# A token tower on one core: three batches of 256-row expert tiles, schedules made during the mixer, four gather buffers, the down-projection ahead of the ranking

### Which function is being tuned?

```python
h = pe[x]                                          # (8, 2048, 128)
h = h + mixer(layernorm(h), W_up, conv, Wq, Wk, Wv, gates, skip, W_down)
xf = layernorm(h).reshape(n, d)                    # n = 16384
probs = softmax(xf @ Wr.T + br)                    # over 8 experts
top2_prob, top2_idx = top_k(probs, 2)
comb = zeros((n, e)).at[arange(n)[:, None], top2_idx].add(top2_prob)
hid = gelu(einsum('nd,edh->enh', xf, W1) + b1)     # 256 wide
o = einsum('enh,ehd->end', hid, W2) + b2
h = h + einsum('ne,end->nd', comb, o)
```

### What does the change do?

1. Tiles have 256 rows (TR), three batches take the chunks 0 to 5, 6 to 11 and 12 to 15 (CUTS 0, 6, 12, 16), with 56, 56 and 40 tiles: 152 in all. The loops over tiles and over combination steps are written out; before, they were hardware loops.
2. The schedules of the first two batches are made inside the mixer, in parts, in the steps 15 to 18 and 27 to 30. They are worked out with one tile on each partition, `schedule_T`, and SP turns them into a row by way of DRAM (`turn_schedule`: three DMAs). The padding of those batches is stored in SP's steps 16 and 28. Expert numbers and rows are then read into registers four tiles at a time.
3. The tiles of the first batch stand directly behind the mixer's last steps. The last three steps are ranked in pieces between the tiles, in the iterations 1 to 22 of the tile loop; the tokens' slots are moved in the iterations 24 to 35 (`move_slots`), and ScalarE changes its function table to the exponential and back at iteration 18.
4. `pick_w1` moves from ScalarE to VectorE, as a copy. `pick_w2` is gone: the contraction and the bias read W2 and b2 in `w2_all`, at an address that is computed from a register.
5. There are four buffers (AHEAD) of loaded tiles, of W1, of fetched rows and of h1; a load or a fetch may run four ahead. Both turned tiles in work share bank 0, half each; expansions go to banks 1 to 4, contractions to 6 and 7.
6. GpSimd no longer copies lists of indices: the gathers take them straight from `ids_T` and `out_slots`, and `cut_slots` is gone.
7. While tiles run, a step is combined at every fifth tile from tile 68 on (COMBINE), ahead of `keep_tile`: 17 steps (BESIDE). The other 15 come after the last tile.
8. On TensorE, `project_down` stands ahead of `rank` in each step of the mixer.

```diff
...
-    TR = 4 * P
+    TR = 2 * P
...
+    CUTS = (0, 3 * NC // 8, 3 * NC // 4, NC)
+    NB = len(CUTS) - 1
+    PER_CHUNK = TOP * B * L // TR
+    BT = [PER_CHUNK * (CUTS[b + 1] - CUTS[b]) + NE for b in range(NB)]
+    T0 = [sum(BT[:b]) for b in range(NB)]
+    NT = sum(BT)
...
+    AHEAD = 4
+    COMBINE = T0[1] + 12
+    BESIDE = (NT - 1 - COMBINE) // 5 + 1
...
+        def experts(engine, first, n):
+
+            _, values = nc.values_load_multi_w_load_instructions(schedule_row[0:1, 1, first:first + n], engines=[engine], min_val=0, max_val=NE - 1)
+            return dict(zip(range(first, first + n), values))
...
+            def pad_regions(b):
+                sp.wait_ge(pad_rows_ready, b + 1)
+                for e in range(0, NE, AHEAD):
+                    _, rows = nc.values_load_multi_w_load_instructions(pad_row[0:1, b, e:e + AHEAD], engines=[mybir.EngineType.SP], min_val=0, max_val=SLOT_ROWS - TR)
+                    for row in rows:
+                        sp.dma_start(slot_in[bass.ds(row, TR), :].rearrange("(p r) d -> p r d", r=RPT),
+                                     zero_rows[:, :].unsqueeze(1).broadcast_to([P, RPT, D])).then_inc(pads_out, 16)
...
+            def turn_schedule(b):
+
+                sp.wait_ge(schedule_ready, b + 1)
+                for j in range(2):
+                    sp.dma_start(schedule_dram[j, T0[b]:T0[b] + BT[b]].unsqueeze(1), schedule_T[0:BT[b], b, j:j + 1]).then_inc(schedule_out, 16)
+                sp.wait_ge(schedule_out, 32 * (b + 1))
+                sp.dma_start(schedule_row[0:1, :, T0[b]:T0[b] + BT[b]], schedule_dram[:, T0[b]:T0[b] + BT[b]].unsqueeze(0)).then_inc(schedule_in, 16)
...
+                for b in range(NB - 1):
+                    if st.n == 2 * CUTS[b + 1] + 4:
+                        pad_regions(b)
+                    if st.n == 2 * CUTS[b + 1] + 7:
+                        turn_schedule(b)
...
+            def load_tiles(first, between=None):
+
+                _, rows = nc.values_load_multi_w_load_instructions(schedule_row[0:1, 0, first:first + AHEAD], engines=[mybir.EngineType.SP], min_val=0, max_val=SLOT_ROWS - TR)
+                for i, row in enumerate(rows):
+                    if first:
+                        wait(sp, tile_T, 1, tile(first + i - AHEAD), 1)
+                    sp.dma_start(tile_rows[i][:, :, :], slot_in[bass.ds(row, TR), :].rearrange("(p r) d -> p r d", r=RPT)).then_inc(tile_rows_in[i], 16)
+                    if between is not None:
+                        between(first + i)
...
-                wait(sp, combined, 1, st.before, 1)
+                wait(sp, combined, 1, st.before.before, 1)
...
+            load_tiles(0)
+            store_h1(LAST)
+            for first in range(AHEAD, PEELED + 2 * AHEAD, AHEAD):
+                load_tiles(first)
+            pad_regions(NB - 1)
+            for g in range(2):
+                wait_dma(sp, h1_stored, Step(NC - 1, g))
+            load_tiles(PEELED + 2 * AHEAD)
+            turn_schedule(NB - 1)
...
+            for first in range(PEELED + 3 * AHEAD, NT, AHEAD):
...
+                load_tiles(first, beside)
...
+                if pv.exists:
+                    project_down(pv, False)
                 if ppp.exists:
                     rank(ppp)
-                if pv.exists:
-                    project_down(pv, False)
...
+                if ppp.exists and ends_batch(ppp):
+                    pe_.wait_ge(total_kept, batch_of(ppp) + 1)
...
+                    T.matmul(bank[1 + t.g + 2 * k][:, 0:TR], w1_now[t.n % AHEAD][:, k * P:(k + 1) * P], tile_xT[t.g][:, :], start=True, stop=True).then_inc(hidden_out, 1)
...
+            def contract(t, e):
...
-                                        w2_now[t.g][:, k, :], start=k == 0, stop=k == FK - 1)
+                                        w2_all[:, bass.ds(e, 1), k * D:(k + 1) * D].rearrange("p o n -> p (o n)"), start=k == 0, stop=k == FK - 1)
...
+            for i in range(NT):
...
+                expand(tile(i))
+                if i % AHEAD == 0:
+                    e = {i - 1: e[i - 1]} if i else {}
+                    e.update(experts(mybir.EngineType.PE, i, AHEAD))
+                if i + 1 < NT:
+                    turn_tile(tile(i + 1))
+                if i:
+                    contract(tile(i - 1), e[i - 1])
+                if i == 1:
...
+            def sum_heads(st, b, between=None):
...
+                    between()
                 wait(dve, inter_scaled, G, st, b + 1)
...
+            def schedule(b, part):
...
+                sum_heads(st, 3, lambda: parts(st))
...
-                V.tensor_copy(tile_xT[t.g][:, :], bank[0][:, :]).then_inc(tile_T_kept, 1)
...
+                V.tensor_copy(tile_xT[t.g][:, :], bank[0][:, t.g * TR:(t.g + 1) * TR]).then_inc(tile_T_kept, 1)
...
+            def pick_w1(t, e):
+                wait(dve, gelu_done, FK, t.before.before, FK)
+                V.tensor_copy(w1_now[t.n % AHEAD][:, :], w1_all[:, bass.ds(e, 1), :].rearrange("p o n -> p (o n)")).then_inc(w1_picked, 1)
...
+            def bias_expert(t, e):
...
+                V.tensor_tensor(tile_out[t.g][:, :, :], bank[6 + t.g][:, 0:TR].rearrange("p (r d) -> p r d", r=RPT),
+                                w2_all[:, bass.ds(e, 1), FK * D:(FK + 1) * D].broadcast_to([P, RPT, D]), ALU.add).then_inc(expert_biased, 1)
...
+            def move_slots(b, part):
+                lo, hi = 2 * CUTS[b] * TOP * G, 2 * CUTS[b + 1] * TOP * G
...
+                if part == 0:
+                    V.tensor_tensor(beyond[:, 0:n, :], slots.unsqueeze(2).broadcast_to([P, n, NE]), region_f[:, b:b + 1, :].broadcast_to([P, n, NE]), ALU.is_ge).then_inc(out_slots_steps, 1)
...
+            dve.wait_ge(schedule_in, 16 * (NB - 1))
+            e = experts(mybir.EngineType.DVE, 0, AHEAD)
+            pick_w1(tile(0), e[0])
+            pick_w1(tile(1), e[1])
+            keep_tile(tile(0))
+            for i in range(NT):
...
+                    e.update(experts(mybir.EngineType.DVE, i + AHEAD, AHEAD))
+                if i >= COMBINE and (i - COMBINE) % 5 == 0:
+                    combine(tile((i - COMBINE) // 5))
+                if i + 1 < NT:
+                    keep_tile(tile(i + 1))
+                if i + 2 < NT:
+                    pick_w1(tile(i + 2), e[i + 2])
+                if i:
+                    bias_expert(tile(i - 1), e[i - 1])
+                if i == 1:
...
+                if PEELED <= i < PEELED + 4 * NB:
+                    move_slots(*divmod(i - PEELED, 4))
+            bias_expert(tile(NT - 1), e[NT - 1])
+            for n in range(BESIDE, NSTEP):
+                combine(tile(n))
...
+                    A.activation(hidden[t.g][:, k, :], bank[1 + t.g + 2 * k][:, 0:TR], ACT.Gelu,
+                                 bias=w1_now[t.n % AHEAD][:, FH + k:FH + k + 1]).then_inc(gelu_done, 1)
...
+            for i in range(NT):
+                bend(tile(i))
+                if i:
+                    store_tile(tile(i - 1))
...
+                if i == 18:
+                    A.preload_act_table_set("natural_log_exp_and_others")
+                    exp_top(LAST.prev)
+                    exp_top(LAST)
+                    A.preload_act_table_set("gelu_and_others")
...
-                wait_apart(pool, (schedule_ready, 1), (slots_cut, st.n + 1), *used)
+                wait(pool, combined, 1, st.before.before, 1)
...
-                    Q.indirect_dma_start(out=expert_rows[st.g][:, j, :], out_offset=None, in_=slot_out[0:rows, :],
-                                         in_offset=bass.IndirectOffsetOnAxis(ap=slot_idx[st.g][:, j:j + 1], axis=0)).then_inc(expert_rows_in[st.g], 16)
...
+                    Q.indirect_dma_start(out=expert_rows[st.n % AHEAD][:, j, :], out_offset=None, in_=slot_out[0:rows, :],
+                                         in_offset=bass.IndirectOffsetOnAxis(ap=out_slots[:, st.n, j:j + 1], axis=0)).then_inc(expert_rows_in[st.n % AHEAD], 16)
+
+            for b in range(NB):
+                for g in range(2):
+                    wait_dma(pool, tile_stored, Step((T0[b] + BT[b]) // 2 - 1, g))
+                pool.wait_ge(slots_at, b + 1)
+                rows = (T0[b] + BT[b]) * TR
+                for n in range(2 * CUTS[b], 2 * CUTS[b + 1]):
+                    fetch(Step(n // 2, n % 2), rows)
```

More of the change, by code:

```diff
@@ L524, in _ @@
[L524 to L534 removed]
+                wait_dma(sp, scattered, Step(CUTS[2] - 1, g), TOP * G)
@@ L571, in _, with beside @@
-            store_out(LAST.prev)
-            store_out(LAST)
+            load_tiles(0)
[7 more added lines that the diff above has]
+            turn_schedule(NB - 1)
+            def beside(i):
+                n, at = divmod(i - COMBINE + 8, 5)
+                if at == 0 and 0 <= n < BESIDE:
+                    load_h1(tile(n))
+                n, at = divmod(i - COMBINE - 6, 5)
+                if at == 0 and n >= 0:
+                    store_out(tile(n))
@@ L573, in _ @@
+            for n in range(stored, NSTEP):
```

(16 more changed lines are left out.)

625 lines of the change are left out of this document (257 added, 368 removed).

### What does the profiler show before the change?

How to read it: one execution, slowest core, us unless ns; L and a number is a source line. 1 busy time by engine, 2 the same in 40 slices (tenths; PEclk the granted TensorE clock), 3 DMA queues, 4 the chain that set the end, 5 groups by cost and what they waited for, 6 DMA issues and landing times. The chain is left out here.

```text
span 1910.5 us, 34208 instructions
## 1 busy us (share of the span) xinstructions
PE 1495.8 (78%) x10371; PEld 1183.9 (62%) x10371; DVE 1303.4 (68%) x4076; ACT 841.7 (44%) x2062; POOL 950.4 (50%) x945
## 2 busy tenths in 40 slices
PE   2498898989889999898989899897299998894000
PEld 1377767777777767777677777776267776563000
DVE  4278888888888888898888888887633334443222
ACT  1354455545554455544655455542045554442000
POOL 1322465455554555555655555545500007776776
PEclk8699999999998999899999998998599999998555
DMA  3522223332233322333233322341234346665333
GB/s 88 167 83 98 106 99 110 109 128 95 95 119 115 111 94 101 104 127 110 98 109 113 126 94 95 120 133 49 83 118 134 132 147 194 202 207 157 96 107 88
DMA packets 128077, 222.65 MB, mean 117 GB/s; under 512 B 20895, under 2 KB 84677, under 8 KB 123845
## 3 DMA queue, kind: packets, MB, share of 16 engines
q1 hardware_dynamic: 85509, 123.93, 18.9%
q0 software_dynamic: 30912, 76.07, 14.0%
q10 hardware_dynamic: 11520, 20.98, 2.9%
HBM read 160.29 MB, written 60.61 MB: 116 GB/s over the span
## 5 line engine op out<-in xcount | busy, mean ns | idle before, releaser
L1636 POOL DMA_INDIRECT expert_rows<-slot_out,slot_idx x256 | 245.5, 959 | 275.8 <-issue 274.6
L1581 POOL TENSOR_SCALAR_AFFINE_SELECT decay<-decay 128x2048 f32<-128x2048 f32 x64 | 126.8, 2001 | 425.2 <-DMA decay<-stab_dram 425.2
L1593 POOL DMA_INDIRECT slot_in<-xn,slot_i x256 | 274.9, 1074 | 99.0 <-issue 74.1
L1422 ACT ACTIVATE decay<-decay,cols 128x128 f32<-128x128 f32 x1024 | 308.2, 387 | 21.6 <-POOL decay L1581 21.6
L722 PE MATMUL bank<-v,decay 128*128 128x132 f32 x2048 | 278.9, 283 | 7.9 <-DVE decay L985 7.9
L722 PEld LDWEIGHTS bank<-v,decay 128*128 128x128 f32 x2048 | 250.7, 192 | 14.9 <-DVE decay L985 11.6
L859 PE MATMUL bank<-tile_xT,w_now 128*128 128x512 f32 x320 | 165.6, 643 | 23.2 <-DVE tile_xT L1275 22.5
L985 DVE TENSOR_TENSOR decay<-bank,decay 128x512 f32<-128x512 f32 x256 | 160.5, 682 | 19.9 <-PE bank L695 13.5
L867 PE MATMUL bank<-w_now,hidden 128*128 128x128 f32 x1280 | 156.4, 276 | 0.0
L1556 POOL DMA_INDIRECT x_rows<-table_x,x_idx x132 | 127.7, 968 | 56.7 <-issue 55.0
L1556 POOL DMA_INDIRECT po_rows<-table_po,po_idx x128 | 125.6, 982 | 57.1 <-issue 55.6
(11 more groups left out here) (186 smaller groups left out, 2777.9 us busy)
## 6 DMA issues: line engine op xcount, KB each, us to landing
decay<-stab_dram SPq DMA_DIRECT2D x32, 2048.0 KB, 7.1
tile_rows<-slot_in SPq DMA_DIRECT2D x80, 256.0 KB
slot_out<-tile_out ACTq DMA_DIRECT2D x80, 256.0 KB
h<-h_sb SPq DMA_DIRECT2D x32, 256.0 KB, 2.7
h_again<-h SPq DMA_DIRECT2D x32, 256.0 KB
out<-out_rows SPq DMA_DIRECT2D x32, 256.0 KB, 2.9
slot_in<-xn,slot_i POOLq DMA_INDIRECT x256, 2.2
expert_rows<-slot_out,slot_idx POOLq DMA_INDIRECT x256
```

Source lines behind the costliest of these rows:

```text
L1422: last = A.activation(e, e, ACT.Exp, bias=cols[st.g][:, 0, b * NH + h:b * NH + h + 1])
L1581: Q.affine_select(out=m, in_=m, compare_op=ALU.is_ge, fill=MASKED, base=0, pattern=[[0, GH // 2], [1, L]], channel_multiplier=-1).then_inc ...
L1593: Q.indirect_dma_start(out=slot_in[:, :], out_offset=bass.IndirectOffsetOnAxis(ap=slot_i[st.g][:, j:j + 1], axis=0), in_=xn[st.g][:, j % G ...
L1636: Q.indirect_dma_start(out=expert_rows[st.g][:, j, :], out_offset=None, in_=slot_out[0:rows, :], in_offset=bass.IndirectOffsetOnAxis(ap=sl ...
```

### What were the times without the change?

| what | value |
|---|---|
| three runs, device us | median 1909.72 (1902.98 to 1915.86) |
| the profiled execution, its own time | 1912.62 us |
| its span | 1910.5 us, 34208 instructions |
| PE busy | 1495.8 us, 78% |
| PEld busy | 1183.9 us, 62% |
| DVE busy | 1303.4 us, 68% |
| ACT busy | 841.7 us, 44% |
| POOL busy | 950.4 us, 50% |

### What was expected?

256 gathers were taken to set the end, started by the chain before them. First tile 1325, ranking 20, tiles 350.3 and 2 gave 1697.3; gathers and tail made 1818.4, 92.1 under 1910.5: median 1817, range 1772 to 1868.

### What happened to the run time?

Change in run time: -3.6%.

The changed kernel takes 1842.81 us (median of four runs, 1840.19 to 1849.67), the kernel before 1910.4 in runs beside it: a ratio of 0.9639, 95% interval 0.9601 to 0.9677. Predicted were 1817 and a gain of 92 us; it gained 68, inside the range. The profiled execution took 1843.65 us with a span of 1841.9, so the forecast's span of 1818.4 came out 23.5 us longer.

A forecast was written before the change was run, and what follows sets the result against it.

The forecast's parts named there:

- the schedule's parts: In eight mixer steps, some five small VectorE instructions put into a 0.94 us wait, plus totals matmuls in two: 4 us.
- Mixer: Down-projection ahead of ranking removes VectorE's two waits, 24.5 us, less 4 for schedule parts: -20, bounds +8 and -43.6.
- The paragraph on the shared port: VectorE/GpSimd port: by the skill's rule each w1 copy would hold a gather, giving 1841; the forecast assumed none held.
- First tile: Tiles straight behind the mixer: tile 0 at 1345.0 instead of 1389.9, -44.9 us; with the mixer's 20, at 1325.
- Ranking among tiles: Ranking, table changes and padding stores moved among the first batch's tiles add 20 us, bounds 5 and 40.
- Tiles: Tiles of 256 rows: 1.97 us of TensorE work plus 0.13 for keeping the turned tile and register addresses, 2.1 us each.
- rival C: Register addresses in the contraction cost 0.69 us once (1907) or for each half of w2 (2012, slower); chance 0.12.
- Combines: Combining at every fifth tile costs TensorE some 1.8 us each, 0.37 a tile, from tile 68; bounds 0 and 0.5.
- the last 11 steps of gathers: After the tiles, from combine 17, 11 steps of gathers take 112.2 us, then 6.6 of tail.
- A: Gathers alone set the end: tiles take 2.0 us, ranking 10, gathers start about 1449 and run free: 1781; chance 0.16.
- B: VectorE's w1 copies each hold a GpSimd gather for 0.43 us beside tiles, 24 us more: 1841; chance 0.12.
- D: Mixer: the down-projection's new order wins nothing, as another wait ends there; 20 us more, 1837; chance 0.15.

The follow-up runs named there:

- e1: Changed kernel with only TensorE's order undone, ranking ahead of the down-projection again: 1875.51 us, ratio 0.9797 to the kernel before.
- e2: Changed kernel with the schedule's parts in the second head's sum instead of the last one's: 1832.63 us, ratio 0.957 to the kernel before.
- e9: Changed kernel with only VectorE's expert-number reads spread, one per iteration; TensorE still reads four every fourth tile: 1848.5 us, ratio 0.9695 to the kernel before.
- e8: Changed kernel with e2, e3, combines moved off register reads, four finished-tile buffers, and VectorE reading one number per tile: 1818.39 us, ratio 0.9516 to the kernel before.
- e3: Changed kernel with ScalarE copying W2 into two buffers again and TensorE reading no register: 1843.43 us, ratio 0.9629 to the kernel before.
- e11: As e8, but VectorE copies W2 too, and ScalarE and TensorE read no numbers: 1801.56 us, ratio 0.9395 to the kernel before.
- e6: Changed kernel with gathers waiting for the combine two steps before instead of four: 1870.04 us, ratio 0.9743 to the kernel before.

### Why was the prediction right, and where it was not?

The sign, the way in which the gain comes about and the place of the end were right; the span forecast was 23.5 us short, in three terms: the schedule's parts in the mixer, the mean tile, and the combines. No run undoes the early schedules, the third batch or the size of the tiles; what these gave is read from the trace alone, and e1 tests the order on TensorE.

*Mixer: forecast -20, measured -11.3.* The last residual sum ends 11.3 us earlier; in the other profiles with this mixer it was between 2.4 and 14.1, so the miss is real and its size rough. The order was worth about what the forecast took: the waits for the scores and the down-projection went (24.5 forecast), and e1 gives 14 to 24 us by the trace and 29 to 32 by the times. The term that was mis-sized is the schedule's parts, taken at 4 us, "some five small instructions, put into that same wait of 0.94 us". With the padding's steps they cost 20.1 (17.5 to 27.8 in the other profiles with them in that place). Most of it is not their work (5.7 us in e2) but their place: the last head's sum is where GpSimd masks, and VectorE's instruction is held until the mask ends. In the worst step, two of them in a row cost 3.6 us, and the step is 5.7 us longer: TensorE's granted clock was 0.92 in it and its busy time 36.87 instead of 34.67 us. The paragraph on the shared port looked at VectorE's copies holding the gathers; the same port in the other direction, in the mixer, was not looked for.

*First tile.* Of the 47.2 us between the residual sum and the first tile, 45.0 are gone. 2.28 us behind the residual sum were forecast, 2.12 came: reads 1.23, two copies 0.50 together (0.86 forecast), and the copy of the tile 0.42.

*Ranking among tiles: forecast 20, measured 20.3*, as 36 tiles took 97.9 us where 27 of 1.98 and 9 of 2.68 make 77.6.

*Tiles: forecast 2.1 us, measured 2.16, but for another reason.* Of the 0.13 taken "for all", none is in keeping the turned tile, and none in forming addresses within a contraction. All of it, 0.18, is four register reads in every fourth tile. TensorE's reads alone cause it (e9), ScalarE's alone too (e8); VectorE's were seen only together with ScalarE's (e3), and where no engine reads four numbers it is gone (e11). In size it is rival C's 0.69 us, paid once in four tiles; but it is the reading and not the address, as the tiles between, whose W2 has an address in a register, take 1.98 us like those of e11, whose W2 is copied.

*Combines: forecast 0.37 us a tile, measured 0.45* (2.61 less 2.16 over 84 tiles). Alone, a combine opens a gap of 1.22 us and costs 1.5 (3.37 + 2.08 less two tiles of 1.98), less than the 1.8 forecast. At tiles 68, 88, 108 and 128 it stands behind VectorE's register reads, and that tile and the next take 2.9 to 4.3 us over their usual 4.66. At tile 108 TensorE then ran close to the lower of its two levels, 1.2 GHz: the granted clock is 0.53 from 1607 to 1614, and 1.00 from 1602 to 1607. The length of the stop does not settle this: tile 88's was longer, 2.29 us against 1.89, and the clock stayed at 1.00 (1553 to 1560). This interaction of combines and reads was not in the sum.

Together 8.6 us of mixer and first tile (1333.56 instead of 1325) and 14.3 of tiles (386.6 instead of 372.3). What lies behind them was right, and by the way that was forecast: combine 17 sets off the last 11 steps of gathers, which take 111.2 us (112.2 forecast). From the last tile's end to the span's end it is 121.7 us, 121.1 forecast, and e6 confirms the two steps that the buffers are worth.

*Rivals.* A: the mean tile was 2.16 and the first gather came at 1480.79, so no. B: 51 gathers had a whole copy of W1 beside them and took 0.947 us (median), the median of all 256; so no. The rule of the prediction's paragraph (the Trainium skill, SBUF — State Buffer, "Who interferes with whom"), read as a price on these copies, did not hold here; that a copy ran in a two-port mode no row shows. C: out by the tiles of 1.98 us. D: out by e1.

### What carries over to other kernels?

Before small VectorE instructions are put into an idle piece of VectorE, look at what GpSimd does in that piece: a tiny instruction on SBUF operands lasted as long as the mask beside it, 1.98 us instead of 0.16, and moving the same instructions some 5 us ahead in the step won it back. Register reads are not in an engine's busy time but are idle time that nothing ends; where several engines read in the same iteration, one can hide the others, and taking one away shows nothing (e3, e9) until the last is gone (e11). Lumps that are free alone should not fall on the same iteration.

### What did the runs show of the hardware that was not expected?

VectorE's copy of 258 columns of W1 from SBUF took 0.288 us (median of 152), the copy of 256 columns from PSUM 0.42; the estimate for the former had been 0.43. Four register reads cost VectorE 1.2 to 1.5 us, ScalarE 2.1 and TensorE 0.7 in a steady tile, while one read per tile on VectorE cost nothing that its idle 0.53 us did not hold. After TensorE's wait of 1.89 us for a turned tile, at 1608, its granted clock was 0.53 for the next tiles; after its wait of 2.29 us at 1557.66 it was 1.00.
